# Row-tiled score matmuls, diagonals through DRAM, and four copied items of scores per unit

**Trace summary.** One profiled execution on the slowest core, in us unless ns is written; L12 is line 12 of the kernel. 1 busy time (PEld: TensorE's weight loads), 2 busy tenths in 40 slices (PEclk: granted clock), 3 DMA queues, 4 the chain that ended last, 5 costly groups with the idle time before them and its releaser, 6 DMA issues.

```text
span 1078.0 us, 17147 instructions
## 1 busy us (share of the span) xinstructions
PE 938.5 (87%) x3777; PEld 533.0 (49%) x3779; DVE 920.6 (85%) x1941; ACT 664.7 (62%) x1511; POOL 530.7 (49%) x650
## 2 busy tenths in 40 slices
PE   4898688889888988888888889889887798799998
PEld 2544344444444444444444444444443676577777
DVE  7599989998998999899989989998999676466665
ACT  3476576767677767676677767676667565322222
POOL 2034328873555666666565566444333500255553
PEclk9899899999999999999999999999999899999999
DMA  9300000000000000000000000000000344211111
GB/s 324 91 1 0 6 0 1 1 6 1 10 15 11 10 10 15 11 10 14 16 16 10 15 11 10 0 25 2 0 1 1 82 132 116 56 48 45 46 46 38
DMA packets 49242, 33.63 MB, mean 31 GB/s; under 512 B 5664, under 2 KB 46624, under 8 KB 48928
## 3 DMA queue, kind: packets, MB, share of 16 engines
q1 hardware_dynamic: 33568, 19.42, 6.1%
q0 software_dynamic: 4096, 8.40, 2.7%
q10 hardware_dynamic: 11520, 5.25, 1.7%
HBM read 16.26 MB, written 16.78 MB: 31 GB/s over the span
## 4 chain that ended last, share of the span: by engine, by line
PE 55%; issue 15%; DVE 9%; ACT 8%; DVEq 0%; POOL 0%; DMA 0%; ACTq 0%; POOLq 0%
PE ps L706 30%; PE ps L826 5%; PE ps L812 5%; DVE masked L952 4%; PE ps L661 4%; ACT ex L588 4%; DVE zero_mark L941 4%; PE ps L772 3%; PE ps L819 2%; ACT kz L533 2%; PE ps L783 2%; PE ps L711 1%; ACT copied_sc L576 1%; PE ps L767 1%; PE ps L778 1%
## 5 line engine op out<-in xcount | busy, mean ns | idle before, releaser
L706 PE MATMUL ps<-qT,kz 128*128 128x512 f32 (+3 forms) x1536 | 584.7, 515 | 87.1 <-DVE nmax L952 70.0
L588 ACT ACTIVATE ex<-masked,nmax 128x512 f32<-128x512 f32 (+7 forms) x512 | 392.8, 768 | 78.0 <-DVE nmax L952 65.3
L706 PEld LDWEIGHTS ps<-qT,kz 128*128 128x128 f32 x1536 | 260.2, 193 | 345.1 <-issue 203.9
L952 DVE CUSTOM_DVE_ANT_0 masked<-ps,zero_mark 128x512 f32<-128x512 f32 (+7 forms) x512 | 369.9, 750 | 6.4 <-DVE zero_mark L941 6.4
L941 DVE TENSOR_SCALAR zero_mark<-ps 128x1024 bf16<-128x1024 f32 (+3 forms) x320 | 299.2, 951 | 45.9 <-PE ps L711 42.1
L441 POOL TENSOR_TENSOR prod<-prod 128x1024 f32<-128x1024 f32 (+2 forms) x192 | 172.6, 899 | 15.1
L434 POOL COPY all_nmax<-nmax 128x16 f32 (+1 forms) x32 | 6.7, 208 | 338.8 <-ACT ex L588 334.9
L436 POOL TENSOR_TENSOR prod<-ex,ident 128x2048 f32<-128x2048 f32 x32 | 145.4, 4544 | 0.0
L711 PE MATMUL ps<-tri_bf,ident_bf 128*128 128x128 bf16 x512 | 113.0, 221 | 0.0
L576 ACT ACTIVATE copied_sc<-ps 128x896 bf16<-128x896 f32 x64 | 51.9, 811 | 96.1 <-PE ps L711 96.1
L533 ACT ACTIVATE kz<-ps 64x1024 f32<-64x1024 f32 x64 | 65.2, 1018 | 57.9 <-PE ps L661 57.5
(11 more groups left out here) (116 smaller groups left out, 813.8 us busy)
## 6 DMA issues: line engine op xcount, KB each, us to landing
routed_dram<-zero_row SPq DMA_DIRECT2D x1, 5120.0 KB, 25.4
xg<-routed_dram SPq DMA_DIRECT2D x80, 64.0 KB, 1.9
expert_out_dram<-qT ACTq DMA_DIRECT2D x80, 64.0 KB, 1.6
x_sb<-x_dram SPq DMA_DIRECT2D x4, 512.0 KB, 5.8
out_dram<-prod SPq DMA_DIRECT2D x32, 64.0 KB, 1.6
gate_up_sb<-gate_up_dram SPq DMA_DIRECT2D x1, 1536.0 KB, 7.0
down_sb<-down_dram SPq DMA_DIRECT2D x1, 1024.0 KB, 9.2
routed_dram<-xs,row_index POOLq DMA_INDIRECT x64, 2.2
```

The source lines that it names most:

```text
L588: ins = nc.scalar.activation(ex[:, s, h * SEQ + P * i:(h + 1) * SEQ], masked[:, n % MASKED, off:off + width(i)], ACT.Exp, bias=nmax[:, s, ...
L706: nc.tensor.matmul(ps[:, at + lo:at + hi], kz[:, s, h, P * i:P * (i + 1)], qT[:, s, P * i + lo:P * i + hi], start=True, stop=lo > 0)
L952: ins = nc.vector.tensor_tensor_reduce(out=masked[:, n % MASKED, off:off + width(i)], in0=ps[:, slot * 2 * BANK + off:slot * 2 * BANK + of ...
```

**Old kernel.**

- median of 3 runs: 1084.75 us (1080.48 to 1086.9)
- span of the profiled execution: 1078.0 us
- TensorE matmuls busy: 938.5 us (87%)
- VectorE busy: 920.6 us (85%)
- ScalarE busy: 664.7 us (62%)
- GpSimd busy: 530.7 us (49%)
- in 645 to 840 us (attention): PE, DVE, ACT, POOL busy: 166.1, 182.5, 137.1, 89.3 us of 195
- in 840 to 1078 us (experts and values): the same: 218.3, 152.0, 90.6, 91.7 us of 238

**Reference program.**

```python
Q = einsum('bse,ned->nbsd', xn, WQ);  K = einsum('bse,ned->nbsd', xn, WK)
scores = einsum('nbsd,nbSd->nbsS', K, Q) / sqrt(64)
scores = triu(scores)
scores = where(scores == 0, finfo(float32).min, scores)
attn = softmax(scores, axis=-1)
v_down = einsum('nbss,nbsd->nbsd', attn, einsum('bse,ned->nbsd', xn, WV_down))
s = xn + mean(einsum('nbsd,nde->nbse', v_down, WV_up), axis=0)
g = silu(moe(xn))            # router softmax, top 2 of 16 experts
out = x + s * g
```

**Patch.** Scores: q and k of both heads lie in the two halves of the partitions, and each score matmul reads only its head's 64 partitions. The matmuls of the two heads are issued in turn, so items 0 to 7 are written in pairs, and a pair waits for both its slots. The zeroed copy of K and its memsets are gone, and K is copied by one instruction.

Diagonals: SyncE stores a unit's exponentials (128 x 2048 fp32, 1 MB) to DRAM, waits, and reads the diagonals back, 16 single words per partition. GpSimd keeps only the two small copies. The next weights are loaded, and later the experts' tokens, behind these transfers in SyncE's order. ScalarE waits for the store before it writes that buffer again.

Marks: COPIED grows from items 3 and 7 to 3, 5, 7 and 9. Buffers th and yv of the expert stage get memory of their own.

```diff
-COPIED = [3, 7]
+COPIED = [3, 5, 7, 9]
-RANKS_UNIT, RANKS_AT = 3, 6
+RANKS_UNIT, RANKS_AT = 3, 5
...
-        kz = sb("kz", [P, SETS, 2, SEQ])
+        kT = sb("kT", [P, SETS, SEQ])
+        gate_buf = sb("gate_buf", [P, 2, WAYS, INNER])
...
+        def diagonal_of(blocks):
+            flat = blocks.rearrange("p c -> (p c)")
+            row = 2 * ROWS * P
+            return bass.AP(flat.tensor, flat.offset, [[row + 1, P], [P, 2 * ROWS], [1, 1]])
...
-            with sp.Fori(1, PAIRS) as hp:
+            def next_weights(hp):
                 sp.wait_ge(proj_ready, 2 * BATCH * hp)
...
+            def diagonals(u, s):
+                sp.wait_ge(exp_done, MASKED + ITEMS * (u + 1))
+                sp.wait_ge(diag_in, 16 * (u + 1))
+                sp.dma_start(exps_dram, ex[:, s, :]).then_inc(ex_stored[s], 16)
+                sp.wait_ge(ex_stored[s], 16 * (u // SETS + 2))
+                sp.dma_start(all_diag[:, u, :], diagonal_of(exps_dram), allow_slow_non_contiguous=True).then_inc(diag_in, 16)
+            for u in range(UNITS):
+                if u % BATCH == BATCH - SETS and u + SETS < UNITS:
+                    next_weights(u // BATCH + 1)
+                diagonals(u, u % SETS)
...
-            def diagonal(u, s):
...
-                pool.wait_ge(unit_done, u + SETS)
-                nc.gpsimd.tensor_copy(all_nmax[:, bass.ds(u, 1), :].rearrange("p a c -> p (a c)"), nmax[:, s, :])
-                nc.gpsimd.tensor_copy(all_esum[:, bass.ds(u, 1), :].rearrange("p a c -> p (a c)"), esum[:, s, :])
-                nc.gpsimd.tensor_tensor(prod[:, :, :], ex[:, s, :].rearrange("p (k c) -> p k c", c=P),
-                                        ident[:, :].unsqueeze(1).to_broadcast([P, 2 * ROWS, P]), ALU.mult).then_inc(pool_step, 1)
-                for k in range(1, LINKS):
...
+            def keep_sums(u, s):
+                pool.wait_ge(exp_done, MASKED + ITEMS * (u + 1))
+                nc.gpsimd.tensor_copy(all_nmax[:, bass.ds(u, 1), :].rearrange("p a c -> p (a c)"), nmax[:, s, :]).then_inc(nmax_kept, 1)
+                nc.gpsimd.tensor_copy(all_esum[:, bass.ds(u, 1), :].rearrange("p a c -> p (a c)"), esum[:, s, :]).then_inc(esum_kept, 1)
...
-                    for h in range(2):
-                        d = slice(h * HDIM, (h + 1) * HDIM)
-                        ins = nc.scalar.activation(kz[d, s, h, :], src[d, :], ACT.Copy)
+                nc.scalar.activation((qT, kT)[k][:, s, :], src, ACT.Copy).then_inc(qk_ready, 1)
...
                 if n == 0:
-                    act.wait_ge(unit_done, u + 1)
+                    act.wait_ge(esum_kept, u + 1)
+                    act.wait_ge(ex_stored[s], 16 * (uses + 1))
...
-                nc.tensor.matmul(ps[:, at + lo:at + hi], kz[:, s, h, P * i:P * (i + 1)], qT[:, s, P * i + lo:P * i + hi],
+                d = slice(h * HDIM, (h + 1) * HDIM)
+                nc.tensor.matmul(ps[:, at + lo:at + hi], kT[d, s, P * i:P * (i + 1)], qT[d, s, P * i + lo:P * i + hi],
                                  start=True, stop=lo > 0)
...
+                        if use < 2 * BIG and use % 2:
+                            continue
                         wait_slot(u, at, end)
...
-                        for h, i, off in ITEM[use]:
-                            for lo, hi in ((0, min(BANK, width(i))), (BANK, width(i))):
+                        if use < 2 * BIG:
+                            wait_slot(u, at + 1, end)
+                            i = use // 2
+                            both = [(slot, 0, 0), (slot_of(use + 1, s), 1, 0)]
+                        else:
+                            i = ITEM[use][0][1]
+                            both = [(slot, 0, 0), (slot, 1, BANK)]
+                        for lo, hi in ((0, min(BANK, width(i))), (BANK, width(i))):
+                            for to, h, off in both:
                                 if lo < hi:
-                                    scores(slot, h, s, i, off, lo, hi)
-                            ins = triangle(slot, off)
-                        ins.then_inc(scores_ready, 1)
+                                    scores(to, h, s, i, off, lo, hi)
+                        for to, h, off in both:
+                            ins = triangle(to, off)
+                            if use < 2 * BIG or h == 1:
+                                ins.then_inc(scores_ready, 1)
```

More of the change, by code:

```diff
@@ L115, in done, with program @@
     return n + WAYS + 1
-RANKS_UNIT, RANKS_AT = 3, 6
-def program(nc, x, wq, wk, wvd, wvu, gate_w, gate_up_w, down_w, out, routed, expert_out):
+RANKS_UNIT, RANKS_AT = 3, 5
+def program(nc, x, wq, wk, wvd, wvu, gate_w, gate_up_w, down_w, out, routed, expert_out, exps_dram):
     ctx = ExitStack()
@@ L178, in within @@
             return flat[:, start:end].rearrange(f"p ({names}) -> p {names}", **{f"b{k}": n for k, n in enumerate(shape)}), end
[L181 to L184, removed]
+        xgT, end = within(kT, 0, WAYS, P)
+        hT, end = within(kT, end, WAYS, P)
+        th, yv = gate_buf[:, 0, :, :], gate_buf[:, 1, :, :]
         yo, end = within(qT, 0, WAYS, EMB)
@@ L221, in program @@
         out_done = [sem(f"out_done{r}") for r in range(RING)]
-        consts, zeros, zero_row_set, list_zero, hm_zero = sem("consts"), sem("zeros"), sem("zero_row_set"), sem("list_zero"), sem("hm_zero")
+        consts, zero_row_set, list_zero, hm_zero = sem("consts"), sem("zero_row_set"), sem("list_zero"), sem("hm_zero")
         dve_step, pool_step = sem("dve_step"), sem("pool_step")
@@ L241, in program @@
         scores_ready, marked, masked_ready = sem("scores_ready"), sem("marked"), sem("masked_ready")
-        exp_done, unit_done = sem("exp_done"), sem("unit_done")
+        exp_done, nmax_kept, esum_kept = sem("exp_done"), sem("nmax_kept"), sem("esum_kept")
+        ex_stored, diag_in = [sem(f"ex_stored{s}") for s in range(SETS)], sem("diag_in")
         recip_ready, prob_ready = sem("recip_ready"), sem("prob_ready")
@@ L276, in _ @@
             sp.dma_start(routed.rearrange("(n p) e -> p n e", p=P), zero_row[:, :].unsqueeze(1).to_broadcast([P, FLOW, EMB])).then_inc(list_zero, 16)
-            with sp.Fori(1, PAIRS) as hp:
+            def next_weights(hp):
                 sp.wait_ge(proj_ready, 2 * BATCH * hp)
-                sp.dma_start(wq_sb[:, :], wq[bass.ds(hp, 1), :, :].rearrange("a e d -> (a e) d")).then_inc(qk_w_in, 16)
-                sp.dma_start(wk_sb[:, :], wk[bass.ds(hp, 1), :, :].rearrange("a e d -> (a e) d")).then_inc(qk_w_in, 16)
+                sp.dma_start(wq_sb[:, :], wq[hp, :, :]).then_inc(qk_w_in, 16)
+                sp.dma_start(wk_sb[:, :], wk[hp, :, :]).then_inc(qk_w_in, 16)
+            def diagonals(u, s):
[8 more added lines that the diff above has]
+                diagonals(u, u % SETS)
             def load(j, r):
@@ L322, in _ @@
             pool.sem_inc(exp_done, MASKED)
-            pool.sem_inc(unit_done, SETS)
+            pool.sem_inc(nmax_kept, SETS)
+            pool.sem_inc(esum_kept, SETS)
+            for s in range(SETS):
+                pool.sem_inc(ex_stored[s], 16)
+            pool.sem_inc(diag_in, 16)
             pool.sem_inc(marked, ITEMS)
@@ L338, in _ @@
             nc.gpsimd.memset(zero_row[:, :], 0.0).then_inc(zero_row_set, 1)
-            pool.wait_ge(zero_row_set, 1)
-            for h in range(2):
-                other = slice((1 - h) * HDIM, (2 - h) * HDIM)
-                nc.gpsimd.memset(kz[other, :, h, :], 0.0).then_inc(zeros, 1)
-                pool.wait_ge(zeros, h + 1)
             nc.gpsimd.iota(iota_tile[:, :], pattern=[[1, FLOW + TURN]], base=-GATE_UP, channel_multiplier=0,
@@ L421, in tile_experts @@
                 nc.gpsimd.tensor_copy(expert_of[:, :], pos[:, :]).then_inc(route_ready, 1)
-            base = steps[0]
-            LINKS = 7
-            def diagonal(u, s):
-                done = base + LINKS * u
+            def keep_sums(u, s):
                 pool.wait_ge(exp_done, MASKED + ITEMS * (u + 1))
-                pool.wait_ge(unit_done, u + SETS)
-                nc.gpsimd.tensor_copy(all_nmax[:, bass.ds(u, 1), :].rearrange("p a c -> p (a c)"), nmax[:, s, :])
-                nc.gpsimd.tensor_copy(all_esum[:, bass.ds(u, 1), :].rearrange("p a c -> p (a c)"), esum[:, s, :])
-                nc.gpsimd.tensor_tensor(prod[:, :, :], ex[:, s, :].rearrange("p (k c) -> p k c", c=P),
-                                        ident[:, :].unsqueeze(1).to_broadcast([P, 2 * ROWS, P]), ALU.mult).then_inc(pool_step, 1)
-                for k in range(1, LINKS):
[L439 to L444, removed]
+                nc.gpsimd.tensor_copy(all_nmax[:, bass.ds(u, 1), :].rearrange("p a c -> p (a c)"), nmax[:, s, :]).then_inc(nmax_kept, 1)
+                nc.gpsimd.tensor_copy(all_esum[:, bass.ds(u, 1), :].rearrange("p a c -> p (a c)"), esum[:, s, :]).then_inc(esum_kept, 1)
             def send(m, r, first):
@@ L461, in _ @@
             for u in range(SETS * SEND):
-                diagonal(u, u % SETS)
+                keep_sums(u, u % SETS)
```

(31 more changed lines are left out.)

**After the run.** Run time stayed within half a per cent, up by 0.46%.

The change made the kernel slightly slower: 1087.4 us against 1080.95 us (medians of 20 runs each), a ratio of 1.0046 with a 95% interval of 1.0026 to 1.0065. The profiled execution took 1086.2 us, that of before 1078.0 us.

What follows compares the result with a forecast made beforehand. The prediction took VectorE to bound the attention stage, 57 to 825 us. The stage gains 68 + 36 - 42 = 62 us and the transfers cost 14 us: 1085 - 62 + 14 = 1037 us, range 985 to 1090.

Steps and rivals of the forecast that it cites:

- The two savings: VectorE's marks in attention: copied marks of 896 columns without GpSimd's multiply, 68 us less; direct marks turned copied, 36 us less.
- What VectorE is spared shortens the kernel one for one: Attention stage, 57 to 825 us: VectorE bounds it, so its savings of 68 + 36 us count in full.
- VectorE waits 75 us for the pairs: Attention stage: items started together wait one mask longer, 2.4 us a unit, 75 us; less idle time, 42 us more.
- 33 us of idle time: Attention stage before the change: VectorE's rows fill some 735 of 768 us; the idle rest is deducted from the waits.
- its first term: Mark 4 in each unit: items 4 and 5 both start after mask 2, so it waits about 1.8 us.
- The other terms: Further VectorE waits in each attention unit: 0.4 us before mark 6 and 0.2 us at the unit's start.
- The two heads overlap in the array: TensorE's paired scores in attention: with full overlap a pair of items takes 1.6 us, not 3 us.
- The rival of the prediction: Attention pairs: heads don't overlap, VectorE waits 3.5 us more a unit, 110 us; about 1145 us; slower overall given 0.19.
- The transfers fit in a unit: Diagonals through DRAM: store of 1 MB about 5 us, single-word read guessed at 10 us, within a unit of 23 us.
- Behind the last unit they cost 14 us: After the last attention unit: the transfers stand ahead of the first expert loads, costing about 14 us.

**Why the prediction was wrong.**

The forecast was 1037 us, 44 us faster than before; the kernel took 1087.4 us, 6.5 us slower. The main cause: the row-tiled scores issued in pairs cost 45.7 us, and so ate the 38 us that the rest of the change earns. With the full-height scores of before, item by item, and everything else as changed, the kernel took 1041.7 us; as changed it took 1087.4 us; before, timed beside that run, it took 1079.6 us. The cost has two sources. A pair of items starts only when both its slots are free, one mask later, so VectorE waits for TensorE where it did not; and TensorE's granted clock falls from 0.99 to 0.84 (mean of 200 to 800 us), so that the awaited pair mostly takes 2.1 to 2.9 us instead of 1.6 us.

Point by point, each step of the prediction first:

- The two savings, faster copied marks and two direct marks fewer, take 68 + 36 = 104 us off VectorE. Right as work: its busy time fell by 112.5 us (920.6 to 808.1 us). The copied mark of 896 columns, which had averaged 2.60 us, takes 0.41 us with GpSimd's 4.53 us multiply gone; with the multiply kept and the paired scores added to the kernel before, it still averaged 1.77 us. The mark read in the timeline began at 425.77 us, inside the multiply, and ended at 429.00 us, 0.25 us after it. The Trainium skill, "SBUF — State Buffer", section "SBUF: two separate sides", calls the port pair that VectorE and GpSimd share an exclusive lock, held for the whole instruction of whichever starts first; the trace agrees, with a factor of six on this mark's mean.
- What VectorE is spared shortens the kernel one for one. That held less far than assumed, even without the pairs: with full-height scores item by item all the savings were worth 38 us, as TensorE was then busy 543 of 600 us and VectorE 504.
- VectorE waits 75 us for the pairs (1.8 us a unit for item 4, 0.4 for item 6, 0.2 at the unit's start), and 33 us of idle time go away: 42 us more. This step failed, by its size: in the same 57 to 825 us its idle time rose by 114 us, from 49 to 163 us. The mechanism was named rightly, and its first term was exact at full clock, 1.81 us. But at the low clock, which the prediction priced at nothing, the wait is 3.2 us, and over all units it averaged 3.07 us: 95 us instead of 56. The other terms: for item 6 26 us instead of 12, for the direct marks of 1024 columns, with which a unit starts, 20 us instead of 6, and ahead of masks and copied marks, priced at nothing, 22 us. That is 163 us instead of 75. The idle time of before was misread as well, as 33 us, from rows added up to 735 of 768 us; with overlaps counted once VectorE was busy 718.9 us and idle 49. This is no part of the failure: deducting 49 us would have made the forecast 16 us shorter still.
- The two heads overlap in the array. Right at full clock: a pair of 768 columns took 1.56 us where one item had taken 1.56 us. The rival of the prediction, pairs that don't overlap at about 1145 us, was not what happened; made real by pairs over all 128 partitions it cost more, 1226.4 us.
- The transfers fit in a unit: right. The store of 1 MB landed in 3.9 us (5 forecast) and the single words in 2.9 us (10 guessed). Behind the last unit they cost 14 us: the gap from VectorE's last mask to the first expert matmul rose from 838.21 - 836.52 = 1.7 us to 844.95 - 835.77 = 9.2 us, so 7.5 us.

With the measured terms the spans agree: 1078.0 - 112.5 + 112.5 + 7.5 = 1085.5 us, against 1086.2 us. This is bookkeeping of VectorE's time, not a proof of the cause. The proof is in the runs.

That the clock is worth tens of microseconds was shown by adding work to the changed kernel: with the projection of Q computed twice in each unit the mean clock rose from 0.84 to 0.93, VectorE's wait for item 4 fell from 95.1 to 71.5 us, and the kernel took 1056.2 us, 31 us less. That the pair's wait costs besides was shown by giving VectorE a mask to do meanwhile: with mask 3 ahead of mark 4 on top, it took 1019.4 us, 37 us less again. Part of these 37 us comes from the wait for item 6 (18.7 to 1.1 us), whose slot is freed earlier by the same move. The two together undo more than the 45.7 us lost.

What stays open is how much of the lower clock comes from idle gaps and how much from the height of the matmuls. Means over 200 to 800 us, all with diagonals through DRAM: full-height scores item by item 0.99, with TensorE busy 543 us; full-height pairs 0.92, busy 483 us; items one by one over 64 partitions 0.87, busy 577 us; pairs over 64 partitions 0.84, busy 441 us. Busy time alone does not order them, so both seem to count; no run here separates them further. In the kernel with single items over 64 partitions one low stretch began like this: TensorE waited 1.29 us up to 491.15 us, ran the next item, and then the item at 492.80 us took 2.92 us, where the one before it, as wide, had taken 1.55 us.

**What to carry to other kernels.**

When a change makes an engine that is not the limit faster, look at which hand-over becomes coarser for it: two heads that overlap in TensorE save nothing if the limiting engine has to wait for the second slot first, and a reordering that gives it other work meanwhile can be worth more than the matmuls saved. Price TensorE's waits at both clock levels when the change leaves it less to do. Time each part of a bundled change alone, and in both orders: here the diagonals and marks earned 38 us on the kernel before but 89 us on top of the paired scores, and these cost 97 us alone and 46 us on top of the rest.

**What the runs showed of the hardware.**

- Computing one projection more in every unit (1.8 us at full clock, 405.77 to 407.60 us) made the kernel 31 us faster; the granted clock rose from 0.84 to 0.93 over 200 to 800 us, and VectorE's wait for the pair of 768 columns was 1.8 to 1.9 us in 22 of 31 units instead of 1.81 us in three.
- TensorE's clock averaged 0.87 in a kernel in which it was busy 96% of the time with score matmuls over 64 partitions, one head at a time, and 0.99 with scores over 128 partitions at 91% busy.
- Row-tiled score matmuls alternating with full-height triangles cost more per item than full-height ones: at 2.4 GHz the next item began 2.08 us after one of 1024 columns, against 1.87 us in the kernel before (417.69 to 419.56 us), and 485.63 - 483.77 = 1.86 us after one of 896 columns against 423.00 - 421.39 = 1.61 us. "TensorEngine Tiling (Array Packing)" of the Trainium skill, section "Key Properties", says that changing the tiling mode drains the engine; the rows fit that, with 0.2 us an item.
- A DMA of 2048 single words from DRAM, one row and one word further on each partition, landed in 2.9 us, less than the 3.9 us of the 1 MB store ahead of it.
